# A selective state-space scan by token blocks of 16, with its preparation by blocks

### Which function is being tuned?

```python
dt = soft_clamp(softplus(x @ Wdt.T + bdt), 0.001, 0.1, 0.5)
B_param, C_param = x @ WB.T, x @ WC.T
A = -exp(soft_clamp(A_log, -5.0, 5.0, 0.5))
dA = exp(soft_clamp(dt[..., None] * A, -8.0, 8.0, 0.5))
dB = dt[..., None] * B_param[:, :, None, :]
def step(h, inp):                       # 112 steps, h is (16, 256, 16)
    h = dAt * h + dBt * xt[..., None]
    h_norm = sqrt(sum(h * h, axis=(1, 2), keepdims=True))
    h = h * minimum(20.0 / (h_norm + 1e-8), 1.0)
    y = einsum('bdn,bn->bd', h, Ct) + Dp * xt
    return (h, y)
x = layernorm(x + y)
```

### Which lines change?

Rows and tokens are laid out by blocks of 16 tokens of all 16 batches (256 rows). Softplus goes in three groups of blocks (0; 1 and 2; 3 to 6) and is computed as max(x, ln(1 + exp(min(x, 30)))). Block 0's decay arguments are made by VectorE for four groups of its steps; for the later blocks ScalarE makes argument and tanh in one activation per (half, n), with scale and bias from A, two for each step of the scan. dt is kept as its tanh; the factor goes into C and into the scale of the square. Pieces of B are stored by transfers of 16 values a row into a zeroed image in DRAM, replicated, so that one transfer a block loads the widened B; pieces of v are stored replicated, and one transfer a block loads them. Blocks 0 and 1 are prepared ahead of the scan, by VectorE; blocks 2 to 6 during it, where VectorE makes v and GpSimd splits it. The scan is unrolled for all 112 steps, with another order of the work in each engine. The host lays x out by blocks. Lines that are removed are, but for four, left out here; they stand in the kernel above.

```diff
-AHEAD = 8
-LEAD = 4
-ACT_WIDENS = 2
-EARLY = 4
...
+COMBOS = 8
+ROW = TB * B * N
+IMAGE = COMBOS * B * ROW
...
+X_COLS = ((0, 1), (1, 2), (2, 4), (4, 7))
+X_ROWS = ((0, 2), (2, 7))
+Z_STEPS = ((1, 4), (4, 8), (8, 12), (12, 16))
+V_STEPS = (2, 3, 4, 5, 6, 7, 8, 11)
...
+        b_image = nc.dram_tensor("b_image", (2, COMBOS, B * TB * B * N), BF16, kind="Internal").ap()
+        v_scratch = nc.dram_tensor("v_pieces", (BLOCKS, COMBOS, CH, P, D), BF16, kind="Internal").ap()
...
+            def store_b(k, q):
+                sp.wait_ge(b_zeroed[k % 2], 16)
+                if k > 1:
+                    sp.wait_ge(b_loaded[k - 2], 16)
+                sp.wait_ge(b_split, 3 if k else q + 1)
+                if k:
+                    sp.wait_ge(b_split, 3 + q + 1)
                 for c in range(CH):
+                    diagonal = b_image[k % 2, q:COMBOS:3].rearrange("j (m n) -> m j n", n=CH * P)[c * P:(c + 1) * P, :, 0:N]
+                    sp.dma_start(diagonal, b_pc[:, q, CH * k + c, :].unsqueeze(1).broadcast_to([P, diagonal.shape[1], N]))\
+                        .then_inc(b_stored[k], 16)
+            def load_b(k):
+                sp.wait_ge(b_stored[k], 6 * 16)
+                rows = bass.AP(b_image.tensor, (k % 2) * IMAGE, [[ROW - N, B], [IMAGE // COMBOS, COMBOS], [1, ROW]])
+                sp.dma_start(b_wide[:, k % 2, :], rows).then_inc(b_loaded[k], 16)
+            def store_v(k, q, c):
+                sp.wait_ge(v_split[q], CH * k + c + 1)
+                count = V_PIECES[q]
+                sp.dma_start(v_scratch[k, 3 * q:3 * q + count, c].rearrange("j p d -> p j d"),
+                             v_all[:, k % 2, q, c].unsqueeze(1).broadcast_to([P, count, D])).then_inc(v_stored[k], 16)
+            def load_v(k):
+                sp.wait_ge(v_stored[k], 6 * 16)
+                sp.dma_start(v_rows[:, k % 2, :], v_scratch[k].rearrange("j c (b t) d -> (c b) j (t d)", b=CB))\
+                    .then_inc(v_loaded[k], 16)
...
+            sp.dma_start(proj_w[:, :, :], a["projT"].rearrange("(h p) n -> p h n", p=P)).then_inc(proj_w_in, 16)
+            load_x_cols(0)
+            sp.dma_start(bdt[:, 0:D], a["L0_attn_bdt"].unsqueeze(0).broadcast_to([P, D])).then_inc(bdt_in, 16)
+            for i in range(1, len(X_COLS)):
+                load_x_cols(i)
+            sp.wait_ge(zeroed, 1)
+            zero_image(0)
+            sp.dma_start(a_exp[:, :, :], a["L0_attn_A_log"].rearrange("(h p) n -> p h n", p=P)).then_inc(param_in[0], 16)
+            sp.dma_start(const[:, :], a["consts"]).then_inc(const_in, 16)
             load_x_rows(0)
+            for q in range(3):
+                store_b(0, q)
+            sp.dma_start(dp1[:, :], a["L0_attn_Dp"].unsqueeze(0).broadcast_to([P, D])).then_inc(param_in[1], 16)
+            store_c(0)
+            store_c(1)
+            zero_image(1)
+            load_b(0)
+            load_c(0, 0, 2)
+            for q in range(3):
+                for c in range(CH):
+                    store_v(0, q, c)
+            for i in range(2):
+                sp.wait_ge(b_zeroed[i], 16)
+            load_v(0)
+            load_x_rows(1)
+            for q in range(3):
+                store_b(1, q)
+            load_b(1)
+            for q in range(3):
+                for c in range(CH):
+                    store_v(1, q, c)
+            load_v(1)
+            for k in range(2, BLOCKS):
+                store_c(k)
+            load_c(1, 2, BLOCKS)
+            for k in range(BLOCKS):
+                if k + 2 < BLOCKS:
+                    for q in range(3):
+                        store_b(k + 2, q)
+                if k:
+                    store_x1(k - 1)
+                if k + 2 < BLOCKS:
+                    for c in range(CH):
+                        for q in range(3):
+                            store_v(k + 2, q, c)
+                    for c in range(CH):
+                        sp.wait_ge(input_done[c], (k + 1) * TB)
+                    load_v(k + 2)
+                    load_b(k + 2)
+            store_x1(BLOCKS - 1)
...
+            def split_v(k, i):
+                c, part = divmod(i, 4)
+                n = CH * k + c + 1
+                rest, (hi, mid, lo) = v_rest[:, k % 2, c], [v[:, k % 2, c] for v in v_pc]
+                if part == 0:
+                    if c == 0:
+                        g.wait_ge(v_stored[k - 2], 6 * 16)
+                    g.wait_ge(v_made, n)
+                    g.tensor_copy(hi, rest).then_inc(v_split[0], 1)
+                if part == 1:
+                    g.wait_ge(v_split[0], n)
+                    g.tensor_tensor(rest, rest, hi, ALU.subtract).then_inc(v_less, 1)
+                if part == 2:
+                    g.wait_ge(v_less, n)
+                    g.tensor_copy(mid, rest).then_inc(v_split[1], 1)
+                if part == 3:
+                    g.wait_ge(v_split[1], n)
+                    g.tensor_tensor(lo, rest, mid, ALU.subtract).then_inc(v_split[2], 1)
...
+            for T in range(L):
+                k, s = step_of(T)
+                inverse_norm(T, 0)
+                inverse_norm(T, 1)
+                if s == 0 and k:
+                    for c in range(CH):
+                        spread_scales(k - 1, c)
+                if s == 1 and k:
+                    for c in range(CH):
+                        spread_c(k, 1, c)
+                if s in V_STEPS and k + 2 < BLOCKS:
+                    split_v(k + 2, V_STEPS.index(s))
...
+            def decay_tanh(m, i, j):
+                hf, n = divmod(2 * i + j, N)
+                if i == 0 and j == 0:
+                    act.wait_ge(dt_cols_done, CH * (m + 1))
+                    if m > 1:
+                        for c in range(CH):
+                            act.wait_ge(decay_turned[c], (m - 1) * TB - 1)
+                act.activation(z_of[m % 2][:, hf, n], dt_cols[:, m % 2, hf].rearrange("p c (b t) -> p (c b) t", t=TB),
+                               ACT.Tanh, bias=a_bias[:, hf, n:n + 1], scale=a_scale[:, hf, n:n + 1]).then_inc(tanh_done, 1)
+            def decay_exp(T):
+                k, s = step_of(T)
+                if k == 0:
+                    act.wait_ge(first_tanh, [s < t1 for _, t1 in Z_STEPS].index(True) + 1)
+                if k and s == 0:
+                    act.wait_ge(tanh_done, 2 * N * k)
+                act.activation(ring[:, k % 2, s], ring[:, k % 2, s], ACT.Exp, scale=16.0).then_inc(decay_done, 1)
...
+            softplus_exp(0, 1)
+            softplus_log(0, 1, 1)
+            act.wait_ge(param_in[0], 16)
+            act.activation(a_exp[:, :, :], a_exp[:, :, :], ACT.Tanh, scale=0.5 / (5.0 + 1e-8)).then_inc(a_done, 1)
+            act.wait_ge(start_set, 1)
+            rows_tanh(0, 1)
+            act.wait_ge(a_done, 1)
+            act.activation(a_exp[:, :, :], a_exp[:, :, :], ACT.Exp, scale=10.0).then_inc(a_done, 1)
+            softplus_exp(1, 3)
+            first_block_tanh(0)
+            softplus_exp(3, 7)
+            for T in (1, 2):
+                decay_exp(T)
+            softplus_log(1, 3, 2)
+            softplus_log(3, 7, 3)
+            rows_tanh(1, 3)
+            first_block_tanh(1)
+            rows_tanh(3, 7)
+            first_block_tanh(2)
+            first_block_tanh(3)
+            act.wait_ge(a_scaled, 3)
+            for T in (-2, -1):
+                for j in range(2):
+                    decay_tanh(*tanh_of(T), j)
+            for T in range(L):
+                k, s = step_of(T)
+                square(T, 0)
+                if s == 0 and k:
+                    take_outputs(k - 1)
+                if tanh_of(T):
+                    decay_tanh(*tanh_of(T), 0)
+                square(T, 1)
+                if tanh_of(T):
+                    decay_tanh(*tanh_of(T), 1)
+                if T + 3 < L:
+                    decay_exp(T + 3)
+            take_outputs(BLOCKS - 1)
...
+            for T in range(L):
+                k, s = step_of(T)
+                norm_product(T, 0)
+                if T + 1 < L:
+                    input_product(T + 1, 0)
+                if T:
+                    output_product(T - 1, 1)
+                norm_product(T, 1)
+                if T + 1 < L:
+                    input_product(T + 1, 1)
+                for c in range(CH):
+                    if T + 2 < L:
+                        pe.wait_ge(decayed_done[c], T + 2)
+                        if s == 2 and k:
+                            row_scale_product(k - 1, c)
+                        turn_decay(T + 2, c)
+                output_product(T, 0)
+                if s in (0, 1) and k + 2 < BLOCKS:
+                    pe.wait_ge(dt_tanh, 2 if k == 0 else 3)
+                    pe.wait_ge(clamped_done[0], T + 1)
+                    pe.wait_ge(dt_cols_done, CH * (k + 2) + s)
+                    turn_rows(k + 2, s, norm_ps[0][:, D:2 * D])
+            output_product(L - 1, 1)
...
+            def limit(k0, k1):
+                dve.wait_ge(bias_added, CH * k1)
```

(186 more changed lines are left out.)

795 lines of the change are left out of this document (307 added, 488 removed).

### What did one profiled run look like?

The page is one execution under the profiler, slowest core; times in us unless marked ns, Lnnn a source line. Parts: engine busy times, 40 slices in busy tenths (PEclk is TensorE's granted clock), DMA queues, the critical chain, the costliest instruction groups (busy, mean ns, idle before and its releaser), DMA issues. The chain is left out here.

```text
span 712.8 us, 12865 instructions
## 1 busy us (share of the span) xinstructions
PE 599.5 (84%) x3498; PEld 458.1 (64%) x3498; DVE 484.1 (68%) x1587; ACT 375.9 (53%) x1077; POOL 342.4 (48%) x646
## 2 busy tenths in 40 slices
PE   3834889999999999999935699999999999999740
PEld 2433556666565666666523589898989898988630
DVE  2799998889898888988843364646464646463446
ACT  0576777787877877787721224242425152424133
POOL 0027878888888888888830222222222222222125
PEclk9955999999999999999975899999999999999965
DMA  7157020030300303010019614030303030300003
GB/s 249 11 154 173 26 49 2 1 89 0 88 0 15 74 0 88 0 33 0 7 42 245 239 35 113 26 112 26 112 26 112 26 112 26 112 13 26 14 13 103
DMA packets 42524, 46.16 MB, mean 65 GB/s; under 512 B 8472, under 2 KB 40200, under 8 KB 41368
## 3 DMA queue, kind: packets, MB, share of 16 engines
q1 hardware_dynamic: 42504, 45.93, 23.3%
HBM read 35.54 MB, written 6.71 MB: 59 GB/s over the span
## 5 line engine op out<-in xcount | busy, mean ns | idle before, releaser
L309 POOL TENSOR_TENSOR scale<-clamped,minus_half 128x1 f32<-128x1 f32 x224 | 138.9, 620 | 53.4 <-DVE clamped L704 52.4
L1017 POOL TENSOR_TENSOR ln_rstd<-ln_var,minus_half_b 112x1 f32<-112x1 f32 x64 | 41.0, 648 | 231.2 <-DVE ln_var L1401 231.2
L545 PE MATMUL y_ps<-x_cols,turned_c 128*128 128x256 f32 x448 | 136.1, 386 | 0.5 <-POOL turned_c L324 0.2
L690 DVE SCALAR_TENSOR_TENSOR x_cols<-decayed,scale,input_ps 128x256 f32<-128x256 f32 x224 | 107.6, 480 | 33.6 <-POOL scale L309 21.2
L448 ACT ACTIVATE x_cols<-x_cols 128x256 f32<-128x256 f32 x224 | 93.3, 416 | 67.1 <-DVE x_cols L690 66.9
L536 PEld LDWEIGHTS norm_ps<-sumsq,const 128*128 128x128 f32 x448 | 67.3, 189 | 81.7 <-ACT x_cols L448 81.4
L301 POOL TENSOR_TENSOR ring<-dt_cols,a_exp 128x128 f32<-128x128 f32 x240 | 102.9, 432 | 5.2 <-ACT dt_cols L424 5.2
L536 PE MATMUL norm_ps<-sumsq,const 128*128 128x1 f32 x448 | 85.8, 261 | 20.3 <-ACT x_cols L448 8.8
L524 PE MATMUL decay_ps<-const,ring 128*128 128x128 f32 x452 | 96.1, 295 | 0.0
L698 DVE TENSOR_TENSOR decayed<-x_cols,decay_ps 128x256 f32<-128x256 f32 x224 | 93.2, 416 | 0.1
L530 PE MATMUL input_ps<-v_rows,b_wide 128*128 (+1 forms) x226 | 62.2, 275 | 11.7 <-DVE b_wide L679 11.7
(11 more groups left out here) (148 smaller groups left out, 1016.0 us busy)
## 6 DMA issues: line engine op xcount, KB each, us to landing
ctx_cols<-in_ctxT SPq DMA_DIRECT2D x16, 375.0 KB
ctx_rows<-in_ctx SPq DMA_DIRECT2D x16, 375.0 KB
v_rows<-v_pieces SPq DMA_DIRECT2D x12, 384.0 KB, 5.2
all_rows<-fresh SPq DMA_DIRECT2D x16, 224.0 KB, 4.4
w<-in_L_xattn_w SPq DMA_DIRECT2D x2, 1024.0 KB, 12.5
gate_w<-in_gateT SPq DMA_DIRECT2D x1, 2048.0 KB, 18.3
x_cols<-in_xT SPq DMA_DIRECT2D x2, 896.0 KB, 9.1
turned_c<-in_x SPq DMA_DIRECT2D x1, 1792.0 KB, 14.5
```

Of the source, the lines that this page charges most:

```text
L309: g.tensor_tensor(scale[c][:, s:s + 1], clamped[c][:, :], minus_half[:, :], ALU.pow)\
L545: pe.matmul(y_ps[c][:, 0:D], turned_set[c][:, s * P:(s + 1) * P], h[c][s % 2], start=(s == 0), stop=(s == TB - 1)).then_inc(y_step[c], 1)
L690: dve.scalar_tensor_tensor(out=h[c][s % 2], in0=decayed[c][:, :], scalar=scale[c][:, (s - 1) % TB:(s - 1) % TB + 1], in1=input_ps[c][:, 0: ...
```

### How fast was the old version?

| | before |
|---|---|
| median of 3 runs | 718.26 us (716.57 to 718.58) |
| profiled execution, its own time | 714.57 us |
| its span | 712.8 us |
| busy: PE, DVE, ACT, POOL | 84%, 68%, 53%, 48% |
| mean granted TensorE clock | 0.936 |
| busy from 218 to 262 us (44 us): PE, DVE, ACT, POOL | 41.10, 38.70, 34.88, 36.82 us |

### Did it help?

Change in run time: -2.7%.

The changed kernel takes 698.37 us (median of 4 runs, 697.02 to 699.79) against 717.92 us (4 runs, 716.57 to 718.58): ratio 0.973, 95% interval 0.9703 to 0.9758. It is 19.6 us faster where 30 us were forecast; 698 lies inside the range of 670 to 708 us.

The account below looks back on a forecast made before the run. The prediction took the preparation before the scan and the 112 steps of two alternating closed loops as what the change acts on: 718.3 - 20 (preparation) - 10 (scan) = 688 us, 8 in 10 between 670 and 708 us.

Parts of the forecast that it names:

- The step from norm to clamp: Scan: putting the second chain's clamp ahead of the next state update saves 0.19 us, allowing 2.47 us a step.
- the free case: Scan step: norm to clamp without a state update in the way, 0.54 us, against 0.73 us for the second chain.
- The sum: Scan: a step falls from 2.66 to 2.57 us, 10 us gained over 112 steps.
- its allowance: Scan step: 2.57 us taken instead of 2.47, for TensorE's products between the norms and GpSimd's split of v.
- The start of the scan: Preparation: only block 0 needed, ScalarE's 18.5 us plus table loads and waits; first state at 44 us, 20 us gained.
- Tail: After the scan: tail and decoder stay as they were, no gain or loss.
- The way to slower: Scan: steps of 2.95 us would cost 32 us against 20 gained, 730 us in all; chance of slower 0.09.
- The tie of both chains: Scan: the moved clamps and extra GpSimd and ScalarE work between powers and squares link both chains, at 2.95 us a step.

### Why was the prediction right in direction and range, and its gain half too large?

**What made the kernel faster.** Most of the gain lies ahead of the scan, where only blocks 0 and 1 are now prepared in full (softplus and tanh are still done for all rows) and no engine widens B any more: 12.5 of the 17.7 us between the traces (first square at 51.7 us instead of 64.3 us). 6.5 us were won in the scan's steps; 1.3 us were given back behind it. Ahead of the scan, the old kernel's last wait was for the widening of B: with it left out (and with it the inputs of the first 56 steps), its first square came at 60.3 us, 4.0 us earlier, and v's pieces, from DRAM, ended last. Giving block 0 no head start in the changed kernel cost 4.6 us (first square 56.3 us, 702.67 us in all). These two were tried on different kernels and needn't add up; about 4 us of the 12.6 us were not isolated.

In the scan, this is what set a step of the old kernel (trace of the kernel before; in the queue the first state update shown is the first chain's, the clamp behind it the second chain's):

```profile
202.87 0.47 DVE L690 SCALAR_TENSOR_TENSOR x_cols<-decayed,scale,input_ps 128x256 f32<-128x256 f32 x1
...
203.26 0.15 DVE L704 TENSOR_SCALAR clamped<-norm_ps 128x1 f32<-128x1 f32 x1
...
203.49 0.66 POOL L309 TENSOR_TENSOR scale<-clamped,minus_half 128x1 f32<-128x1 f32 x1 [0.27 <-DVE clamped L704]
...
204.18 0.48 DVE L690 SCALAR_TENSOR_TENSOR x_cols<-decayed,scale,input_ps 128x256 f32<-128x256 f32 x1
...
204.58 0.15 DVE L704 TENSOR_SCALAR clamped<-norm_ps 128x1 f32<-128x1 f32 x1
...
204.81 0.55 POOL L309 TENSOR_TENSOR scale<-clamped,minus_half 128x1 f32<-128x1 f32 x1 [0.28 <-DVE clamped L704]
...
205.40 0.48 DVE L690 SCALAR_TENSOR_TENSOR x_cols<-decayed,scale,input_ps 128x256 f32<-128x256 f32 x1
...
205.71 0.45 POOL L357 TENSOR_TENSOR x_cols<-x_cols,dp 128x128 f32<-128x128 f32 x1
...
205.79 0.15 DVE L704 TENSOR_SCALAR clamped<-norm_ps 128x1 f32<-128x1 f32 x1
...
206.12 0.73 POOL L309 TENSOR_TENSOR scale<-clamped,minus_half 128x1 f32<-128x1 f32 x1
...
206.88 0.48 DVE L690 SCALAR_TENSOR_TENSOR x_cols<-decayed,scale,input_ps 128x256 f32<-128x256 f32 x1
```

Each clamp stands behind the other chain's state update, so that state, clamp, power, other state, clamp, power close a loop of 2.53 us (0.39, 0.23, 0.69, 0.40, 0.23, 0.59). Where GpSimd has work of a block's output beside its share of the decay arguments, a power starts late or takes longer: the step from 205.40 us has a skip product (L357) ahead of the power and takes 2.69 us, to 208.09 us. In each block four such steps take 2.70 us, and the one with the spread of scales and C takes 3.06 us. These steps lift the mean to 2.645 us. The table gives the mean of a step in blocks 1 to 5, and in brackets the tenth step of a block, a plain one:

| step of the scan, blocks 1 to 5 | second clamp behind the next state | second clamp ahead of it |
|---|---|---|
| kernel before, arguments made on VectorE and GpSimd | 2.645 us (2.54) | 2.709 us (2.62) |
| changed kernel, tanh writes packed | 2.58 to 2.61 us (2.57) | 2.48 to 2.51 us (2.48) |
| changed kernel as it is | not run | 2.57 to 2.61 us (2.58) |

So the changed kernel's plain step is no shorter than the old one's: ScalarE fills 2.58 us. What it gained in blocks 1 to 5 is that steps with output work are no longer much longer than the others (2.58 us where the old kernel had 2.70 and 3.06 us; its own longest is the first of a block, with 2.88 us); GpSimd was busy for 116 of 195 us there, before for 163. In block 6, without tanh activations, the early clamp shows: 2.48 us. The early clamp alone, put into the old kernel, made it slower (722.46 us, ratio 1.0088); taken back out of the changed kernel with packed tanh writes it cost 10.1 us. It closes another loop through both chains, which holds the stretch from the first chain's state to its decay; in the old kernel the decay arguments stand in that stretch and the loop takes 2.62 us, in the changed one 2.48 us. The two kernels differ in more than the arguments (unrolling, the order on each engine); these parts weren't tried one by one.

**The step from norm to clamp.** The prediction took 0.54 us from norm to clamp as the free case and 0.73 us as the second chain's, whose clamp it saw behind the first chain's next state update, and took the difference, 0.19 us, off the step. It read the chains the wrong way round. The 0.73 us is the first chain's, behind the second chain's state, and that clamp was not moved; the one that was moved had 0.54 us, and that wasn't free either: both take 0.42 us now. The first chain's lateness vanished because the second chain's state now comes earlier ahead of its clamp (0.91 us behind the first chain's, before 1.31 us or more). The order itself was worth 0.10 us a step in the changed kernel with packed writes, and lost 0.06 us in the old one. A wait that is removed shortens a step only down to the next loop; that loop had to be summed.

**The price of the new tanh.** The sum gave 2.57 us a step; measured were 2.60 us, close by luck, for the reason was another. The forecast laid its allowance on TensorE's products between the norms and on GpSimd's split of v, and left the new activations unpriced. In fact ScalarE was full (194.8 of 195 us busy from 95 to 290 us). Each of the 192 tanh activations writes its 256 results 2,048 bytes apart and takes 818 ns; with packed writes (the decay factors so land at wrong places, the work is the same) it takes 585 ns, and the kernel 686.39 us instead of 698.37. So the far writes took back 12 us, nearly twice the 6.5 us that the scan gained. The Trainium skill, in "Advanced Engine Details and Errata", section "SBUF Cachelines", states that SBUF has lines of 16 bytes and that an access to another line each time pays a penalty. The 233 ns between the two forms agree with its direction. The Trainium skill, in "ScalarE: Activation LUTs", section "What ACT_TABLE_LOAD costs", gives 186 ns + 0.833 ns an element, and about 93 ns more for each of scale and bias that is read from memory: by that page an estimate of 399 ns for a square of 256 elements and of 585 ns for a packed tanh. The traces agree, with 409 and 585 ns.

**The start of the scan.** The forecast put the first state at 44 us, so 20 us gained. It summed ScalarE's work for softplus and tanh to 18.5 us, near the 19.7 us in the trace, and with a start at 10 us left 15.5 us for table loads and waits. The trace of the changed kernel has 5.1 us of table loads and 15.7 us of waits there, and four tanh activations for block 1 that weren't counted (2.4 us up to the first square). The longest wait, 9.95 us, is for the first group of decay arguments. The next, 3.80 and 1.28 us, are for the last two groups, which stand last in VectorE's queue, behind the split of v for a block that starts some 50 us later. With all arguments of block 0 made first, the first square came at 45.3 us and the kernel took 692.07 us. The term that was mis-sized is this one: 12.6 us instead of 20; 6.4 of the missing 7.4 us is the place of two groups of arguments in a queue.

**Tail.** Taken as unchanged, it grew by 1.3 us. In the trace the last skip product of GpSimd (0.73 us) stands ahead of the spread of the last scales; that this is the cause wasn't tried.

**The way to slower.** The 2.95 us a step that it feared did not come. The tie of both chains that it named exists, but as a loop of 2.48 us; GpSimd, which holds the powers and the split of v, had less to do than before.

### What carries over to other kernels?

Before a late instruction is moved forward in an in-order queue, sum the loop that the new order closes, with all that stands between on that queue; the early clamp gained 0.10 us a step in one kernel and lost 0.06 us in the other. And tell by the order of the queue, not by eye, which chain a row belongs to. When a change replaces instructions by one of a new form, find its price before adding up: the same 256 elements took 409 ns on ScalarE as a square, 585 ns as a tanh with scale and bias from memory, and 818 ns with the results far apart as well. Where the first block gets a head start, everything that it needs has to stand first in every queue; two groups of arguments in the wrong place put the first square 6.4 us later here.

### What did the runs show of the hardware?

An activation of 128 x 256 fp32 elements took 818 ns writing at a distance of 2,048 bytes and 585 ns writing side by side, with the same function, scale and bias; so the distance cost 0.91 ns an element of its duration. The next activation started 0.62 us after it with far writes and 0.50 us with packed ones, so ScalarE lost 0.12 us by it, about half. With all 112 steps unrolled the last blocks showed no added cost: block 6 of the changed kernel ran at 2.483 us a step, the sum of its loop, and instruction transfers rose from 0.23 to 0.48 MB.
